# Cross-attention softmax: sums of exponentials by halvings on GpSimd and a short VectorE sum

## The diff under test

The exponentials lose `accum_out`. GpSimd adds the two halves of each head's 128 exponentials, then the halves of the 64, in two groups of eight heads, and then the halves of the 32 for all heads at once. VectorE sums the remaining 16 numbers of each head and inverts the sum. GpSimd's copy of the context moves from a loop that runs as far ahead as it can into the same turns. ScalarE also waits, before it overwrites a buffer of exponentials, for the first halvings that read it.

```diff
+        half = m.sb("exp_sums_64", [128, XH, S // 2])
+        quarter = m.sb("exp_sums_32", [128, XH, S // 4])
+        eighth = m.sb("exp_sums_16", [128, 2, XH, S // 8])
...
-                with pool.Fori(0, B // 2) as i:
-                    for u in range(2):
-                        b = 2 * i + u
-
-                        pool.wait_ge(tr_mm, free(b))
-                        pool.tensor_copy(xc[:, u, 1, :], at(ctx, b)).then_inc(ctx_done, 1)
+                pool.sem_inc(eighth_done, 1)
+
+                def sums(b, u):
+
+                    pool.wait_ge(eighth_done, b + 1)
+                    for r in range(2):
+                        hs = slice(8 * r, 8 * r + 8)
+                        pool.wait_ge(exp_done, NB * (b + 1) + 2 * r + 2)
+                        pool.tensor_tensor(half[:, hs, :], e[:, u, hs, 0:S // 2], e[:, u, hs, S // 2:S], ALU.add)\
+                            .then_inc(half_done, 1)
+                        pool.wait_ge(half_done, 2 * b + r + 1)
+                        pool.tensor_tensor(quarter[:, hs, :], half[:, hs, 0:S // 4], half[:, hs, S // 4:S // 2], ALU.add)\
+                            .then_inc(quarter_done, 1)
+                    if not isinstance(b, int) or b >= 2:
+                        pool.wait_ge(sum_done, b - 1)
+                    pool.wait_ge(quarter_done, 2 * b + 2)
+                    pool.tensor_tensor(eighth[:, u, :, :], quarter[:, :, 0:S // 8], quarter[:, :, S // 8:S // 4], ALU.add)\
+                        .then_inc(eighth_done, 1)
+
+                def context(b, u):
+
+                    pool.wait_ge(tr_mm, free(b))
+                    pool.tensor_copy(xc[:, u, 1, :], at(ctx, b)).then_inc(ctx_done, 1)
+
+                def turn(t, u):
+                    if there(t + 1):
+                        context(t + 1, 1 - u)
+                    if there(t - 1):
+                        sums(t - 1, 1 - u)
+
+                context(0, 0)
+                turns(pool, turn)
...
+                    if k % 2 == 0 and (not isinstance(b, int) or b >= 2):
+                        act.wait_ge(half_done, 2 * b - 3 + k // 2)
                     act.wait_ge(max_done, banks(b, k))
                     for h in range(4 * k, 4 * k + 4):
                         j = h % 4
                         ins = act.activation(e[:, u, h, :], p_s[k][:, j * S:(j + 1) * S], ACT.Exp,
-                                             bias=nmx[:, u, h:h + 1], accum_out=sm[:, u, h:h + 1])
+                                             bias=nmx[:, u, h:h + 1])
...
-                        dve.wait_ge(exp_done, NB * (t + 1))
+                        dve.wait_ge(eighth_done, t + 1)
+                        dve.tensor_reduce(sm[:, 1 - u, :], eighth[:, 1 - u, :, :], AX.X, ALU.add).then_inc(sum_done, 1)
+                        dve.wait_ge(sum_done, t)
                         step.mark(dve.reciprocal(sm[:, 1 - u, :], sm[:, 1 - u, :]))
```

More of the change, by code:

```diff
@@ L1146, in cross_attention @@
         w_in, c_in, m_in = (m.sem(n) for n in ("xw_in", "ctx_in", "mask_in"))
+        half_done, quarter_done, eighth_done, sum_done = (
+            m.sem(n) for n in ("half_done", "quarter_done", "eighth_done", "x_sum_done"))
         setup, dve_x, var_done, root_done = (m.sem(n) for n in ("x_setup", "dve_x", "x_var", "x_root"))
```

## The program it belongs to

```python
q = proj(query, Wq); k = proj(key, Wk); v = proj(value, Wv)
scores = jnp.einsum('bhqd,bhkd->bhqk', q, k) / jnp.sqrt(jnp.float32(D_K))
scores = jnp.where(m, scores, jnp.float32(-1000000000.0))
p_attn = jax.nn.softmax(scores, axis=-1)
p_attn = jnp.where(m, p_attn, 0.0)
x = jnp.einsum('bhqk,bhkd->bhqd', p_attn, v)
x = x.transpose(0, 2, 1, 3).reshape(B, S, D_MODEL)
return x @ Wo.T
```

## The kernel as it stood

| what | value |
|---|---|
| time, median of 3 runs | 1745.74 us (1744.81 to 1747.6) |
| profiled execution | 1740.73 us, span 1738.8 us |
| busy, whole span | PE 79%, DVE 62%, ACT 42%, POOL 25% |
| cross-attention, 940 to 1000 us | PE 52.16, DVE 43.48, ACT 50.35, POOL 2.06 of 60 us |
| granted TensorE clock, 940 to 1000 us | 1.00 |

### Profiler output for the unedited kernel

How to read it: one execution, slowest core, us unless ns; L and a number is a source line. 1 busy time by engine, 2 the same in 40 slices (tenths; PEclk the granted TensorE clock), 3 DMA queues, 4 the chain that set the end, 5 groups by cost and what they waited for, 6 DMA issues and landing times. The chain is left out here.

```text
span 1738.8 us, 28438 instructions
## 1 busy us (share of the span) xinstructions
PE 1378.6 (79%) x8772; PEld 919.8 (53%) x8772; DVE 1083.7 (62%) x1747; ACT 730.9 (42%) x2236; POOL 441.9 (25%) x469
## 2 busy tenths in 40 slices
PE   4976669989997069304788888778888877999999
PEld 3645569967776058303455555423333324566667
DVE  4434389323334911574577777659999972777776
ACT  1345411112223134211588888556666632422321
POOL 1222222233231000312000000038888880000000
PEclk9998755579999579657699999879999996999999
DMA  2001154500000000003000000000000003000000
GB/s 85 0 0 24 31 163 125 189 10 11 10 12 7 0 3 0 0 2 98 6 0 0 0 0 0 25 0 0 1 0 1 0 0 110 1 7 12 6 6 18
DMA packets 59309, 41.94 MB, mean 24 GB/s; under 512 B 36801, under 2 KB 54337, under 8 KB 58689
## 3 DMA queue, kind: packets, MB, share of 16 engines
q0 software_dynamic: 4608, 16.78, 3.2%
q1 hardware_dynamic: 15266, 16.75, 3.0%
q10 hardware_dynamic: 39392, 7.88, 2.2%
HBM read 35.10 MB, written 6.29 MB: 24 GB/s over the span
## 5 line engine op out<-in xcount | busy, mean ns | idle before, releaser
L1308 ACT ACTIVATE exp_scores<-p_score,neg_score_max 128x128 f32<-128x128 f32 x512 | 182.2, 385 | 28.2 <-DVE neg_score_max L1371 28.2
L1549 PE MATMUL p_slots_in<-logits,x_slots_in 128*128 128x512 f32 x256 | 134.1, 615 | 29.7 <-ACT x_slots_in L1614 22.5
L1793 PEld LDWEIGHTS p_y<-slots_out,exp_t 128*128 128x128 f32 x1024 | 130.8, 192 | 38.3 <-issue 30.9
L1825 ACT ACTIVATE exp_t<-p_comb 128x512 f32<-128x512 f32 x128 | 76.4, 597 | 162.7 <-PE p_comb L1784 162.7
L1541 PE MATMUL p_logit<-phi_t,x_slots_in_t 128*128 128x512 f32 x256 | 135.2, 617 | 1.0 <-ACT x_slots_in_t L1585 0.5
L1782 PE MATMUL p_comb<-x_t,phi_t 128*128 (+1 forms) x256 | 132.6, 600 | 1.7 <-POOL slot_sel L1772 1.7
L1499 POOL TENSOR_TENSOR logits<-logits,slot_max 128x2048 f32<-128x2048 f32 x32 | 116.5, 3641 | 63.6 <-DVE neg_expert_max L1638 39.9
L1793 PE MATMUL p_y<-slots_out,exp_t 128*128 128x128 f32 x1024 | 131.2, 275 | 0.0
L474 PE MATMUL p_fir<-v_flipped,toeplitz 128*128 128x32 f32 x512 | 110.9, 401 | 14.5 <-DMA toeplitz<-in_fir_taps 14.5
L474 PEld LDWEIGHTS p_fir<-v_flipped,toeplitz 128*128 128x128 f32 x512 | 109.9, 332 | 19.5 <-DMA toeplitz<-in_fir_taps 15.9
L1638 DVE TENSOR_REDUCE neg_expert_max<-logits 128x32 f32<-128x2048 f32 x32 | 119.2, 3724 | 0.0
(11 more groups left out here) (260 smaller groups left out, 2802.6 us busy)
## 6 DMA issues: line engine op xcount, KB each, us to landing
toeplitz<-in_fir_taps POOLq DMA_DIRECT2D x32, 512.0 KB, 5.6
expert_w<-in_expert_w SPq DMA_DIRECT2D x1, 4096.0 KB
x_res<-in_x SPq DMA_DIRECT2D x4, 512.0 KB, 11.4
scratch_blocks<-diag_blocks ACTq DMA_DIRECT2D x32, 64.0 KB, 1.8
low<-scratch_blocks SPq DMA_DIRECT2D x1, 2048.0 KB, 8.9
scratch_inv<-inv SPq DMA_DIRECT2D x1, 2048.0 KB, 10.4
inv_blocks<-scratch_inv ACTq DMA_DIRECT2D x64, 32.0 KB, 1.8
mask<-in_mask SPq DMA_DIRECT2D x4, 512.0 KB, 7.0
```

The lines of the kernel that those rows point to most:

```text
L1308: ins = act.activation(e[:, u, h, :], p_s[k][:, j * S:(j + 1) * S], ACT.Exp, bias=nmx[:, u, h:h + 1], accum_out=sm[:, u, h:h + 1])
L1549: mm = pe.matmul(p_x[q][:, :], xs[:, (v - USE) % 2, :], lg[:, (v - USE) % NL, 512 * q:512 * q + 512], start=False, stop=True, skip_group_c ...
L1793: mm = pe.matmul(p_y[u][:, j * D:(j + 1) * D], ec[:, u, k, j * S:(j + 1) * S], g.yt[:, k, :], start=k == 0 and j == 0, stop=k == ET - 1, s ...
```

## Measured

Slower: a run takes 3.8% more time than it did.

The kernel after takes 1810.49 us (median of 4 runs, 1808.72 to 1814.51), the kernel before 1745.28 us beside it. The ratio is 1.0378, 95% interval [1.0353, 1.0402]: 65 us slower, where 14 us were forecast.

A forecast was written before the change was run, and what follows sets the result against it. VectorE and TensorE were taken to bound each cross-attention turn; 0.45 us more for the reduction and its wait, 14.4 us in 32 turns, with nothing for ScalarE or GpSimd, gave 1760 us, between 1754 and 1769.

The forecast's parts named there:

- VectorE and TensorE set the turn and ScalarE does not: In cross-attention VectorE and TensorE bound each turn; ScalarE waits up to 0.9 us, so removing its reads counts nothing.
- 0.45 us for the reduction and its wait, 14.4 us in all: On VectorE ahead of the reciprocal: 420 ns reduction plus 0.12 us wait, less 0.09 us overlap, over 32 turns.
- GpSimd's halvings should stay off the path: GpSimd's halvings, 2.45 us from the end of ScalarE's exponentials, finish at about 1005.7, before VectorE asks at 1006.15.
- Without the reads ScalarE ends earlier still: On ScalarE, dropping sixteen accumulator reads a turn ends the exponentials before 1003.26, extra margin for GpSimd's halvings; no size given.

The follow-up runs named there:

- both halvings later: The change with GpSimd's first halving waiting for VectorE's scaled sums and its second for the layer norm: 1772.36 us, ratio 1.0139 to the kernel before.

## Afterwards

### Why the prediction was wrong

**The main cause.** In most turns two VectorE instructions, the scaled sums (the inverted sums spread over the channels) and a layer norm, stood still until a GpSimd addition that had begun before them was done: 1.19 and 1.22 us in the median, in place of 0.29 and 0.35. With one wait added that starts the first addition after the scaled sums, and no work taken away, the kernel took 1.0144 times the time of before; the change as it stands took 1.0378 times. That wait alone brings back about 41 us of the 65 (0.0234 x 1745 us): the scaled sums were short again, and in its trace only the last of 31 turns had a lowered TensorE clock, against 15 in the change.

**That VectorE and TensorE set the turn and ScalarE does not: right.** ScalarE lost 512 accumulator reads, and no turn became shorter. With the reads gone and no GpSimd halvings, most turns took 8.96 us against 8.50 before. With the reads put back and the halvings kept, the turns at a granted clock of 1.00 in which nothing stalled took 8.96 us as well.

**0.45 us for the reduction and its wait, 14.4 us in all: right.** The scaled sums began 0.45 us later after the turn's first maxima. With the reduction and without the halvings the kernel took 1766.38 us beside 1748.66, or 18 us more; three turns of 10.3 us, each with a mean granted clock of 0.83, account for most of what exceeds 14.

**"GpSimd's halvings should stay off the path": the step that failed.** It was judged by arrival alone, and there it held: the halvings were put at 2.45 us and took 2.94, and still the last addition ended 0.9 us before VectorE asked. What was left out is that GpSimd's additions also hold up VectorE's tensor_scalar while they run. The stall of the scaled sums lies in the stretch in which VectorE works without a pause, up to 0.90 us a turn; the stalled layer norm had idle time behind it and used it up, and pushed the next maxima by some 0.2 us. With 0.45 us for the reduction a turn with both stalls in full grows by 1.55, and such turns went from 8.50 to 10.07 us at a granted clock of 1.00.

The rule was there to be read. The Trainium skill, "SBUF — State Buffer", section "Who interferes with whom", says that VectorE and GpSimd share one pair of SBUF ports, that tensor_scalar can enter modes that take it, that a VectorE instruction with at most one SBUF input outside those modes does not, and that whoever issues first holds it for the whole instruction. The trace agrees in the turn shown: the tensor_scalar that started 0.17 us after an addition ended 0.09 us after it, while the maxima, which read PSUM, took 1.27 us for two beside an addition of 0.72 us. No run here shows the ports themselves, or the mode in which the two instructions ran.

**"Without the reads ScalarE ends earlier still", counted as a margin: wrong in its sign.** In the change the earlier exponentials released the first addition 0.17 us ahead of the scaled sums. With the accumulator kept and unread, the scaled sums took their usual 0.29 us in 24 of 32 turns, and the kernel took 1793.15 us, faster than the change although ScalarE did all its old work. It stayed 44 us above before. The margin was small, and in 8 of 32 turns the scaled sums took 0.9 us or more. In its trace the 31 turns grew by 40.4 us: 14 by the reduction and 6.6 by these stalls; most of the rest lies in 11 turns with a mean granted clock below 1.00.

**TensorE's clock was left out of the sum.** In a turn with the stalls in full, TensorE's gap ahead of the transposed inverse sums grew from 1.07 to 2.20 us. The stage ran at 1.00 before, and after the change at 0.86 to 0.97 in the windows of 60 us from 900 to 1140. Of the 63.5 us by which 31 turns grew, the reduction makes 14, the stalls of the scaled sums 19.8 and the pushed maxima about 5; the other 25 or so lie in the 15 turns with a lower clock. No run changed the clock alone, so this share is read from the traces and not shown by an experiment.

### What to carry to other kernels

Before moving work to an idle GpSimd, list the VectorE instructions that will run at the same time, and not only when the result is needed; in this stage a 0.3 us tensor_scalar from SBUF to SBUF took up to 1.4 us beside a GpSimd addition of 1.27 us, while reductions and copies out of PSUM kept their times. If the two meet, put a wait on GpSimd so that its long instructions start behind the sensitive ones: one wait was worth 41 us here. Taking work off an engine that waits anyway can still move others into each other's way.

### What the runs showed of the hardware

- A tensor_scalar that began up to 0.95 us after the start of a GpSimd addition of 1.27 us ended 0.07 to 0.10 us after that addition: begun 0.17 us after its start it took 1.19 us, 0.03 us after it 1.32, and 0.95 us after it 0.40. By the records, the one that starts first does not always go first. In three turns the tensor_scalar's record begins 0.01 to 0.07 us ahead of the addition's, and it took 1.36 to 1.42 us all the same; where it began 0.15 us or more ahead, it took its usual time.
- The accumulator read is cheaper than its record. Four exponentials without it took 1.14 us; four with it ran from 1004.27 to 1005.78 in the kernel before, 1.51 us. That is an estimated 0.09 us a read, where the profile records 0.225 us for each.
- TensorE's granted clock was lowered more often in kernels with a longer gap ahead of the transposed inverse sums. Of 31 turns its mean was below 1.00 in 1, the first, with a gap of 1.07 us (the kernel before); in 1, the last, with 1.25 to 1.30 in most turns (the first halving later); in 3 with 1.53 in most turns (the reduction alone); in 6 with 1.53 in most turns (both halvings later); in 11 with 1.2 to 2.3 (the accumulator kept); and in 15 of the change, where the gap was 2.15 us or more in 19 of 32 turns. It is no rule for the single turn: from 966 to 1016 us the change ran at 1.00 with gaps of 2.16 us or more.
